# Eight-stage model on one core: weights loaded a stage ahead, router stores queued first, state space restarted by group

### Which function is being tuned?

```python
def _L1_ffn_ref(x, Wr, W1, b1, W2, b2):            # expert choice, 8 experts
    xt = x.reshape(N, D)
    scores = softmax(xt @ Wr, axis=-1)
    G, idx = top_k(scores.T, k)                    # each expert picks its k rows
    X_in = xt[idx]
    h = gelu(einsum('ekd,edh->ekh', X_in, W1) + b1[:, None, :])
    X_e = einsum('ekh,ehd->ekd', h, W2) + b2[:, None, :]
    out = zeros((N, D)).at[idx.reshape(-1)].add((G[..., None] * X_e).reshape(E * k, D))
...
def _L2_attn_ref(x, W_in, conv_w, ...):            # state space, 256 channels, 16 states
    xn = (x - mu) / sqrt(var + 1e-05) * ln_w + ln_b
    x_inner, z = split(xn @ W_in.T, 2)
    u = silu(causal_conv4(x_inner) + conv_b)
    dt_low, B_ssm, C_ssm = split(u @ W_x.T, [64, 80])
    dt = clip(softplus(dt_low @ W_dt.T + b_dt) + 0.001, 0.001, 0.1)
    def step(h, inp):
        h = exp(dt_t[:, :, None] * A) * h + (dt_t * u_t)[:, :, None] * B_t[:, None, :]
        y = einsum('bdn,bn->bd', h, C_t)
    y = (y + u * D_param) * silu(z)
    return y @ W_out.T + residual
...
x = x + _L1_ffn_ref(_layernorm(x), ...)
x = x + _L2_attn_ref(_layernorm(x), ...)
x = x + _L2_ffn_ref(_layernorm(x), ...)            # 32 routed experts and a shared one
x = x + _L3_attn_ref(_layernorm(x), ...)           # minimal GRU
```

### What does the change do?

Weights of the state space, the routed experts and the GRU are held in SBUF outside the stages and loaded during the stage before. The router's row stores come before the copy of x and the expert weights in the queue. The state space takes over the reload, the row statistics and the norm factors, first for group 0 alone, and has a beginning of its own for that group (`first`). In each group the cap of dt moves from VectorE to GpSimd and its offset to ScalarE; the addition to x with its row statistics moves from the last state of the next group to behind the first scan of the group after; the split of C's rows becomes two GpSimd operations and a ScalarE copy instead of four GpSimd operations. Its core:

```diff
+def held_weights(nc, res, name, shapes, w):
+
+    sc = res["scope"]
+    tiles = {n: sc.sb(f"{name}_{n}", *(shape if isinstance(shape, tuple) else (shape,))) for n, shape in shapes.items()}
+    loaded = sc.sem(f"{name}_loaded")
+
+    def load(sp, only=None):
+        for i, n in enumerate(tiles):
+            if only is None or i == only:
+                sp.dma_start(tiles[n][:], w[n]).then_inc(loaded, 16)
+
+    res[name] = (tiles, loaded, 16 * len(tiles))
+    return load
...
+        same, prior, tcol = so.sb("same", [P, P]), so.sb("prior", [P, P]), so.sb("tcol", [TILES, 1])
+        small = so.sem("small")
+
         def loads(sp):
+            for dst, src in ((same, "same"), (prior, "before"), (tcol, "tcol")):
+                sp.dma_start(dst[:], w[src]).then_inc(small, 16)
+
+        def late_loads(sp):
             sp.dma_start(sum_v, x[:]).then_inc(copied, 16)
             for dst, src in ((w1, "w1"), (w2, "w2"), (b1, "b1"), (b2, "b2"), (iota, "iota"), (slot, "slot")):
...
-            if keep is not None:
-                for g in range(GROUPS):
-                    wait(sp, xn_ready, G * (g + 1))
-                    sp.dma_start(keep[:, G * g:G * g + G, 0:D], xn[g % NX][:]).then_inc(kept[g % NX], 16)
-                for i in range(NX):
-                    wait(sp, kept[i], 16 * (GROUPS // NX))
+            for g in range(GROUPS):
+                wait(sp, xn_ready, G * (g + 1))
+                sp.dma_start(keep[:, G * g:G * g + G, 0:D], xn[g % NX][:]).then_inc(kept[g % NX], 16)
+            late_loads(sp)
+            for i in range(NX):
+                wait(sp, kept[i], 16 * (GROUPS // NX))
...
-                for i in range(8):
-                    sp.dma_start(x[:, 8 * i:8 * i + 8], sum_v[:, 8 * i:8 * i + 8]).then_inc(back[i], 16)
+                for lo, hi, back in res["back"]:
+                    sp.dma_start(x[:, lo:hi], sum_v[:, lo:hi]).then_inc(back, 16)
...
-            def split(b, j):
-
-                wait(pool, s["m_read"], U * b + 5)
-                wait(pool, s["mulB"], N * (b - 1) + 12)
-                lo, hi = slice(32, 64), slice(64, 96)
-                nc.gpsimd.tensor_tensor(br[hi], bf[hi], bc[j][hi], ALU.subtract).then_inc(s["pseq"], 1)
-                nc.gpsimd.tensor_tensor(b2[hi], bf[hi], bc[j][hi], ALU.subtract).then_inc(s["pseq"], 1)
-                wait(pool, s["pseq"], 2 * b + 2)
-                nc.gpsimd.tensor_tensor(bc[j][hi], br[hi], b2[hi], ALU.subtract).then_inc(s["bc_ready"], 1)
-                nc.gpsimd.tensor_tensor(bc[j][lo], bf[lo], bc[j][lo], ALU.subtract).then_inc(s["bc_ready"], 1)
-                wait(pool, s["bc_ready"], 2 * b + 2)
+            def rest_of_rows(b, j):
+
+                wait(pool, s["m_read"], U * b + (BF_AT if b else BF_FIRST))
+                wait(pool, s["rest_copied"], b)
+                wait(pool, s["mulB"], N * (b - 1) + 13)
+                nc.gpsimd.tensor_tensor(br[64:P], bf[64:P], bc[j][64:P], ALU.subtract).then_inc(s["pseq"], 1)
+                wait(pool, s["pseq"], b + 1)
+
+            def last_rows(b, j):
+
+                wait(pool, s["rest_copied"], b + 1)
+                wait(pool, s["mulB"], N * (b - 1) + 15)
+                wait(pool, s["capped"], b + 1 if b else 0)
+                nc.gpsimd.tensor_tensor(bc[j][96:P], br[96:P], bc[j][96:P], ALU.subtract).then_inc(s["bc_ready"], 1)
+                wait(pool, s["bc_ready"], b + 1)
...
+            def cap(b):
+
+                wait(pool, s["m_read"], U * b + ET_AT)
+                nc.gpsimd.tensor_scalar(et[:], et[:], CAP, 0.0, ALU.min, ALU.max).then_inc(s["capped"], 1)
...
+            def first():
+
+                root(1, 0, G)
+                root(2, 0, G)
+                wait(act, s["factored"], 3)
+                for t in range(G):
+                    nc.scalar.activation(xn[:, t], x[:, t], ACT.Identity, bias=shift[:, t:t + 1],
+                                         scale=res["rstd2"][:, t:t + 1]).then_inc(s["xn_ready"], 1)
+                wait(act, s["f_mm"], 1)
+                wait(act, s["set_up"], 1)
+                nc.scalar.activation(xnp[:, :, 3:PADW], M[:].rearrange("p (b s) -> p b s", b=NB), ACT.Identity,
+                                     bias=lnb[:], scale=lnw[:]).then_inc(s["m_read"], 1)
+                root(3, G, TILES)
+                wait(act, s["f_mm"], 2)
+                nc.scalar.activation(u[0][:, 0], Y[0][:], ACT.Identity, bias=cbias[:, 0:1]).then_inc(s["m_read"], 1)
+                root(4, G, TILES)
+                wait(act, s["f_mm"], 3)
+                nc.scalar.activation(u[0][:, 1], Y[1][:], ACT.Identity, bias=cbias[:, 1:2]).then_inc(s["m_read"], 1)
+                wait(act, s["m_read"], 3)
+                nc.scalar.activation(u[0][:], u[0][:], ACT.Silu).then_inc(s["u_ready"], 1)
+                wait(act, s["f_mm"], 4)
...
                     wait(act, s["capped"], b + 1)
                     nc.scalar.activation(et[:], et[:], ACT.Ln, bias=1.0).then_inc(s["ln_done"], 1)
+                    wait(act, s["ln_done"], b + 1)
+                    wait(act, s["scanned"], N * (b - 1))
+                    nc.scalar.activation(dtA[j][:], et[:], ACT.Identity, bias=least[:]).then_inc(s["dt_done"], 1)
                 if n in (11, 12):
                     c = n - 11
                     wait(act, s["y_ready"], g)
                     wait(act, s["f_mm"], U * b + 8 + c)
                     nc.scalar.activation(sz[j][:, c], M[:], ACT.Copy).then_inc(s["m_read"], 1)
+                if n == 11:
+                    wait(act, s["pseq"], b + 1)
+                    nc.scalar.activation(bc[j][64:P], br[64:P], ACT.Copy).then_inc(s["rest_copied"], 1)
                 if n == 13:
...
-                b, j = g + 1, (k + 1) % 2
-                if n == 11:
-                    wait(v, s["m_read"], U * b + 7)
-
-                    nc.vector.tensor_scalar(et[:], et[:], CAP, None, ALU.min).then_inc(s["capped"], 1)
-                if n == 13:
-                    wait(v, s["ln_done"], b + 1)
-                    nc.vector.tensor_scalar(dtA[j][:], et[:], 0.001, 0.001, ALU.add, ALU.max).then_inc(s["dt_clipped"], 1)
...
+            for part, (lo, hi, back) in enumerate(res["back"]):
+                v.wait_ge(back, 16)
+                for t in range(lo, hi):
+                    last = nc.vector.bn_stats(stats[:, t, :], x[:, t, :])
+                then(last)
+                if part == 0:
+                    factors(0, 0, G)
+            factors(1, G, TILES)
...
-                if n == 15:
+                if n == N:
...
+                    if on(-2) and n == 0:
+                        finish(g - 2, k, N)
                     if on(-1):
                         finish(g - 1, (k + 1) % 2, n)
...
+                wait(pe, s["set_up"], 2)
+                wait(pe, s["m_read"], 1)
+                for c in range(CH):
+                    for t in range(4):
+                        last = nc.tensor.matmul(Y[c][:].rearrange("p (b s) -> p b s", b=NB), wk[:, t, c * P:c * P + P],
+                                                xnp[:, :, t:t + S], start=(t == 0), stop=(t == 3))
+                    last.then_inc(s["f_mm"], 1)
```

More of the change, by code:

```diff
@@ L1032, in _, with gru_weights, routed_weights, state_weights @@
             straight(pe, step, GROUPS, 2)
-def lowrank_weights(nc, res, w):
[L1037 to L1047, removed]
+def held_weights(nc, res, name, shapes, w):
[8 more added lines that the diff above has]
+    return load
+def lowrank_weights(nc, res, w):
+    return held_weights(nc, res, "low", {"u1": [P, P], "v1": [P, P], "u2": [P, 4, 32], "v2": [P, P], "b1": [P, 4],
+                                         "b2": [P, P]}, w)
+def gru_weights(nc, res, w):
+    return held_weights(nc, res, "gru", {"wz": [P, P], "wh": [P, P], "bz": [P, 1], "bh": [P, 1], "swish": [P, 1],
+                                         "gamma": [P, G, P], "beta": [P, G, P]}, w)
+def routed_weights(nc, res, w):
+    return held_weights(nc, res, "routed", {"wr": [P, 32], "bias": [P, G, 32], "fresh": [P, G, 32],
+                                            "wg": [P, 17, P], "wu": [P, 17, P],
+                                            "wd": [P, 17, P]}, w)
+def state_weights(nc, res, w):
+    half, vec = [P, 2, P], [P, 2]
+    return held_weights(nc, res, "state", {"win": [P, 4, P], "cw": [P, 4, 2 * P], "la": [P, 2, 16], "cbias": vec,
+                                           "bdt": vec, "dpar": vec, "lnw": [P, 1], "lnb": [P, 1], "wdl": half,
+                                           "wbc": half, "wdt": half, "wout": half, "sel": ([P, 32, P], BF16)}, w)
 def lowrank_ffn(nc, res, name, out):
@@ L1299, in _ @@
         def _(pe):
-            pe.wait_ge(loaded, 16 * len(loads))
+            pe.wait_ge(loaded, LOADS)
             def step(g, k, on):
@@ L1586, in router_scores @@
         sc = Scope(nc, ctx, name + "r")
-        NX = 4 if keep is not None else 2
+        NX = 4
         wr = sc.sb("wr", [P, E])
@@ L1647, in step @@
```

(135 more changed lines are left out.)

114 lines of the change are left out of this document (65 added, 49 removed).

### Where does the old version spend its time?

The page is one execution under the profiler, slowest core; times in us unless marked ns, Lnnn a source line. Parts: engine busy times, 40 slices in busy tenths (PEclk is TensorE's granted clock), DMA queues, the critical chain, the costliest instruction groups (busy, mean ns, idle before and its releaser), DMA issues. The chain is left out here.

```text
span 4121.5 us, 60315 instructions
## 1 busy us (share of the span) xinstructions
PE 3433.0 (83%) x20989; PEld 2119.0 (51%) x21044; DVE 2923.0 (71%) x6308; ACT 1910.0 (46%) x3495; POOL 1529.9 (37%) x1002
## 2 busy tenths in 40 slices
PE   5999998969999962877558888888877999999767
PEld 3767675647777752544323333333334666666423
DVE  7888887557777736333259999999995666666575
ACT  2655565225556520322146666666652222232365
POOL 2311111631121101788647777877860000000062
PEclk9999999989999965999879999999998999999868
DMA  6333331024444340333322222222213222222101
GB/s 150 89 90 88 92 87 35 1 51 104 102 102 101 86 132 11 43 43 43 73 69 67 76 69 62 78 67 62 80 54 106 92 93 90 92 91 93 54 1 42
DMA packets 238095, 305.25 MB, mean 74 GB/s; under 512 B 45986, under 2 KB 157315, under 8 KB 227540
## 3 DMA queue, kind: packets, MB, share of 16 engines
q1 hardware_dynamic: 203876, 280.11, 24.8%
q0 software_dynamic: 22528, 17.32, 3.2%
q10 hardware_dynamic: 11392, 3.97, 0.5%
HBM read 243.54 MB, written 56.56 MB: 73 GB/s over the span
## 5 line engine op out<-in xcount | busy, mean ns | idle before, releaser
L574 DVE TENSOR_REDUCE a_Mx<-a_Sx 128x2 f32<-128x512 f32 (+1 forms) x1024 | 590.5, 618 | 173.0 <-PE a_Sx L626 126.7
L2163 POOL TENSOR_TENSOR a_inp<-a_dtu,a_Bs 128x1024 f32<-128x1024 f32 x256 | 605.1, 2385 | 94.9 <-DVE a_h L2327 93.7
L2327 DVE TENSOR_TENSOR_SCAN a_h<-a_dA,a_inp 128x1024 f32<-128x1024 f32 x256 | 584.3, 2282 | 5.3 <-ACT a_dA L2255 5.3
L2417 PE MATMUL a_Y<-a_hc,g_ident 128*128 128x512 f32 x1024 | 520.8, 634 | 8.1 <-DVE a_hc L2337 8.0
L347 POOL TENSOR_TENSOR a_rest<-a_qk,a_parts 128x512 f32<-128x512 f32 x64 | 75.3, 1177 | 917.5 <-ACT a_parts L399 917.5
L2255 ACT ACTIVATE a_dA<-a_dtA,a_A 128x512 f32<-128x512 f32 x512 | 331.3, 682 | 174.6 <-DVE a_h L2327 173.9
L413 ACT ACTIVATE a_Pr<-a_SA 128x512 f32<-128x512 f32 x512 | 305.1, 596 | 167.9 <-DVE a_SA L524 79.3
L623 PE MATMUL a_Sx<-att_Kp,att_Qp 96*128 96x256 bf16 (+1 forms) x2048 | 347.2, 262 | 41.6 <-DMA att_Qp<-a_crows 18.5
L1990 ACT ACTIVATE f_sg<-f_GB 128x512 f32<-128x512 f32 x272 | 162.6, 598 | 470.2 <-PE f_GB L2039 470.0
L2066 PEld LDWEIGHTS f_OUT<-f_wd,f_hm 128*128 128x128 f32 x2176 | 284.2, 191 | 139.5 <-issue 112.6
L1957 DVE TENSOR_TENSOR f_sg<-f_sg,f_UB 128x512 f32<-128x512 f32 x256 | 175.9, 687 | 232.7 <-PE f_UB L2041 210.2
(11 more groups left out here) (441 smaller groups left out, 7007.6 us busy)
## 6 DMA issues: line engine op xcount, KB each, us to landing
a_Bs<-a_brows SPq DMA_DIRECT2D x256, 256.0 KB, 3.3
f_Cs<-f_crows SPq DMA_DIRECT2D x512, 128.0 KB, 2.9
att_Qp<-a_packing SPq DMA_DIRECT2D x192, 192.0 KB
att_Kp<-a_packing SPq DMA_DIRECT2D x192, 192.0 KB
a_packing<-a_parts SPq DMA_DIRECT2D x64, 384.0 KB, 2.8
a_packing<-a_parts SPq DMA_DIRECT2D x64, 128.0 KB, 2.8
g_x<-x SPq DMA_DIRECT2D x8, 512.0 KB, 7.3
f_sum<-g_x SPq DMA_DIRECT2D x1, 4096.0 KB, 13.1
```

Source lines behind the costliest of these rows:

```text
L574: nc.vector.tensor_reduce(Mx[(k + 2 - (j < LATE)) % 2][:, t, 2 * jj:2 * jj + 2], Sx[t][:, 0:2 * wd].rearrange("p (h q) -> p h q", h=2), AX ...
L2163: nc.gpsimd.tensor_tensor(inp[n % Q][:], dtu[k][:], Bs[n % Q][:].unsqueeze(1).to_broadcast([P, CH, GT]), ALU.mult).then_inc(s["mulB"], 1)
L2327: nc.vector.tensor_tensor_scan(h[n % 2][:].rearrange("p c q -> p (c q)"), dA[m % 2][:].rearrange("p c q -> p (c q)"), inp[n % Q][:].rearra ...
L2417: nc.tensor.matmul(Y[c][:], ident[:], hc[n % Q][:, c], start=(n == 0), stop=(n == N - 1))\
```

### How long did it take before?

| | before |
|---|---|
| median of 3 runs, us | 4124.1 (4123.56 to 4127.41) |
| the profiled execution: its own time, us | 4123.32 |
| its span, us | 4121.5 |
| VectorE busy over the span | 2923.0 us, 71% |
| TensorE busy | 3433.0 us, 83% |
| ScalarE busy | 1910.0 us, 46% |
| GpSimd busy | 1529.9 us, 37% |

### What was predicted before the run?

The prediction took the change to act in three places, each bound by one chain, with VectorE setting the pace in steady groups. Gains of 18 + 28 + 30 + 7 = 83 us gave 4041 us, between 4015 and 4068.

### Did it help?

Faster: a run takes 1.6% less time than it did.

| | before | after |
|---|---|---|
| median, us | 4125.76 (4 runs) | 4060.06 (4 runs, 4057.12 to 4066.28) |
| ratio, 95% interval | | 0.9843 [0.9826, 0.9860] |
| the profiled execution: time, span | 4123.32, 4121.5 | 4057.12, 4055.3 |
| VectorE, ScalarE, GpSimd busy, us | 2923.0, 1910.0, 1529.9 | 2907.7, 1939.0, 1501.5 |

The account below looks back on a forecast made before the run.

Parts of the forecast that it names:

- Router: In the router, VectorE's 19.4 us wait for its row stores goes once they are queued first: 18 us gained.
- Start of the state space: At the state space's start, some 42 us of the 70.8 us before the first scan remain: 28 us gained.
- a hold of ScalarE by the later tiles: At the state space's start, the later tiles' statistics may hold ScalarE a little; no separate size given.
- GRU and routed experts: The GRU no longer waits 5.5 us for its weights and the routed experts gain a little: 7 us together.
- Steady groups of the state space: VectorE sets the pace; 2.8 us a group times 15, or 42, less the wait for the decay: 30 us gained.
- an idle stretch before the skip product: On VectorE in steady groups, 16.3 us over some 11.25 groups, 1.4 us each, to be filled by the addition.
- this chain: At group borders, ScalarE now makes the offset, so the next group's first scan waits about a us for its decay.
- GpSimd has room: In the steady groups, GpSimd trades two split operations for the cap and has room; no separate size given.

### Why was the prediction right in sign and range, and 19 us too bold?

The main cause of the gain of 65.7 us is in the beginnings of stages and not in the groups. By the two traces, some 20 us come from the router, whose stores no longer queue behind 8 MB of other transfers (with the old order put back the kernel took 22 us more), 26 us from the start of the state space, and 8 us from its groups. Of the 26 us, the weights loaded a stage ahead are worth about half: with their loads put back at the stage's start the kernel took 13.7 us more. The rest is what reload, statistics and factors for the first group alone gave; no run isolates it.

Point by point, forecast against what each stretch gained from one trace to the other:

- *Router, 18 us, since the wait of 19.4 us for the stores goes:* 20.3 us in the router, 1.9 us given back up to the reload of x. Right.
- *Start of the state space, 28 us, with 42 us left from the first statistics to the first scan:* 26.3 us, with 39.6 us left, but the first statistics came 8.6 us after the reload's issue where it had been 3.7. Right in size. It had also named a hold of ScalarE by the later tiles: ScalarE waited 9.80 us for their factors, of which some 2 us were on the group's path.
- *GRU and routed experts, 7 us, most of it the GRU's wait of 5.5 us for weights:* 5.6 us at the GRU and 4.7 us from the last scan of the state space to the GRU. Right for the GRU, somewhat low for the rest.
- *Steady groups of the state space, 30 us:* 8.0 us. This is the step that failed.
- 3.4 us of the profiled pair arose ahead of the changed code, so they belong to neither.

The failed step was that VectorE "loses the cap and the offset, ... and fills with the addition an idle stretch before the skip product" (u times D plus the sum of the states, which ends a group), a gain of 2.8 us a group, less about one for a first scan that waits for its decay. It added the savings as if each were independent. The runs make a square of it, the time of a usual group in us (the means are 61.1 and 60.0 above, 59.2 and 60.5 below):

| | addition at its old place, the last state | addition at the border, behind the next group's first scan |
|---|---|---|
| cap and offset on VectorE (the kernel before, and it with the move alone) | 61.48 | 60.07 |
| cap and offset elsewhere (the changed kernel with the move undone, and as it is) | 59.15 | 60.64 |

The rows also differ in the rest of the change, the split of C's rows above all. Moved alone in the old kernel, the addition is worth 1.41 us a group and 17.6 us in all. In the changed kernel the same move costs 1.49 us a group and 16 us in all: with it undone, 4043.87 us against 4060.06. Two things turned its sign.

First, the next group's first decay. With cap and offset off VectorE the scans come 1.3 us sooner, while ScalarE, with the offset of 1.15 us added, is done later. At its old place the addition's 1.48 us stood beside that wait and were free; at the border they are not, and VectorE waits 1.49 us for ScalarE. The prediction had this chain, and priced it at about a microsecond of loss, not as the place in which the addition could hide. The loss came to 1.85 us a group: the next group's first scan came 1.58 us later behind the operation ahead of it than a scan without a wait, and the last state's 0.27 us later.

Second, the idle stretch that the addition was to fill was not a fixed gap. In the kernel before, TensorE had been idle for 2.79 us before the border. At 11 of 14 borders its granted clock over the border's matmuls was then 0.55 to 0.60 of full speed (its two levels are 1.2 and 2.4 GHz, so most of that time was at the lower), four of them took 3.1 to 3.6 us where 1.9 is usual, and VectorE waited for them. At the other three, after the same 2.79 us, the clock was 1.00, the matmuls took 1.88 us, and there was no stretch. With cap and offset gone and the addition at its old place, TensorE was idle for 1.7 to 2.0 us before each border, the matmuls took 1.88 us at all of them, and no stretch was left, so that the move had nothing to fill. Why the clock stayed up was not isolated by a run. The shorter idle time goes with it, but the three borders show that it is not the idle time before the border alone.

An estimate in the terms of the sum, from these figures: cap and offset gave 1.3 us in 15 groups, some 19 us; the stretch had been 17 us in all; the waits took back 1.85 us a group, some 27 us. That leaves 9 us, near the 8.0 us measured.

ScalarE was not the only limit. With the Silu of its gate moved behind the border, the kernel gained only 7 us, since GpSimd's product for the same scan came 0.94 us late. GpSimd waits until the rows of B have been stored and reloaded, 9.7 us there, and then runs nearly without a gap to the border. The prediction had said that GpSimd has room. It has, but while it waits for the rows and not behind that wait: four operations of the old split, 1.15 us each, had stood in that wait, and three of 1.04 to 1.16 us now stand behind it. So a further saving on ScalarE alone is worth about half a microsecond a group.

Table loads take much of ScalarE's time there: at a border of the changed kernel it works for 14.1 us without a gap, and four of them are in it. The Trainium skill, ScalarE: Activation LUTs, section What ACT_TABLE_LOAD costs, gives about 1283 ns for the load and some 1380 ns of drain, 2.66 us for a switch. The trace agrees with the first (1283 ns) and not with the second: a load started at 2355.96, 0.02 us after the decay had ended, and the logarithm behind it at 2357.26, so a switch cost 1.30 us here.

### What carries over to other kernels?

Savings beside a common wait don't add up: before two of them are summed, ask whether the second one's work already lies in the wait that the first one opens, and time the second move with the first in place. A gap read from the kernel before may be made of slow matmuls, and vanish without being filled. Moving work to an engine with idle time helps only where that idle time is: look whether it lies ahead of or behind what the engine waits for. Order a queue by who waits first, and issue a stage's small loads a stage ahead; these gains came close to what the waits had said (19.4 us of wait and 20.3 us gained in the router, 5.5 and 5.6 us in the GRU).

### What did the runs show of the hardware?

- The offset of dt on VectorE (128x1024 in float32, one input) took 686 ns in the kernel before, where GpSimd stood idle waiting for it. With the offset put back on VectorE in the changed kernel it met a subtraction of GpSimd (32 rows of 512) at each of 15 borders. At 13 the subtraction had started first: it took its 1.15 to 1.16 us, and VectorE's operation took 1.22 to 1.68 us and ended 0.54 to 0.56 us after it, however late it had started. At two VectorE had started first, by 0.05 and 0.08 us: its operation took 0.69 us, and the subtraction 1.65 and 1.63 us. The Trainium skill, SBUF — State Buffer, section SBUF: two separate sides, says of the port pair that the two engines share: "The shared pair is an **exclusive lock**, not a bandwidth split". The trace agrees: at all 15 borders the operation that started first ran at its full speed, and the other was late by what was left of it, less some 0.14 us.
- Behind the 13 the next GpSimd product took 2.67 to 2.70 us in place of 2.36; it had started while VectorE's operation still ran.
- A subtraction on GpSimd took 1157 ns over 64 partitions and had taken 1152 ns over 32: twice the rows in one operation cost nothing.
